# The first tiles transposed before their scale is known, and weight chunks issued by TensorE's use

### What does this kernel compute?

```python
h = jnp.maximum(_layernorm(x, axis=-1), 0.0)      # (x - mean) / sqrt(var + eps), then relu
...
q = x @ wq.T + bq            # layer 0: also k and v, 1024 x 1024 each
q2 = (q @ wiq.T + biq)       # also k2 and v2
...                          # masked attention with 16 heads
return out @ wo.T + bo
```

### What was edited?

Two parts. In the head, `u` is transposed as it is, without a scale. Its first half is made by VectorE and its second by ScalarE. The variance is put on a diagonal and multiplied by a matrix of ones, so that every partition holds the 96 variances as a row; its root and reciprocal are taken there, and the copy from PSUM to `h_t` becomes a product with it, in four pieces of two tiles. The last four transposes stand inside the first weight chunk. One warm-up matmul fewer is run.

In the loads, chunk n is issued when TensorE has used chunk n - 4 (n - 5 from chunk 12 on, n - 6 from chunk 20 on), and only chunk 3 still waits for a chunk to land.

```diff
+def ahead_of(n):
+    return 4 if n < 12 else 5 if n < 20 else RAW_RING
-WARM_UP = 10
+WARM_UP = 9
...
+        std_cols, rstd_cols = k_t[:, 0, :], k_t[:, 1, :]
+        all_ones = k_t[0:N, 2:4, :].rearrange("p a n -> p (a n)")[:, 0:P]
...
-                if n >= RAW_RING:
-                    old = LOADS[n - RAW_RING]
+                ahead = ahead_of(n)
+                if n >= ahead:
+                    old = LOADS[n - ahead]
...
-                if IN_FLIGHT <= n < len(WHOLE):
+                elif n >= IN_FLIGHT:
                     wait_raw(sp_, LOADS[n - IN_FLIGHT])
...
-            root(0)
+            act.wait_ge(ev("mv0"), 1)
+            act.activation(minus_mean[:, 0:1], mv[:, 0, 0:1], ACT.Copy, scale=-1.0).then_inc(ev("minus0"), 1)
+            act.wait_ge(ev("var_cols"), 1)
+            act.activation(std_cols, ps[:, 6, 0:N], ACT.Sqrt, bias=eps_t[:]).then_inc(ev("std0"), 1)
+            act.wait_ge(ev("minus0"), 1)
+            act.activation(u[:, HALF:D], xa[0:N, HALF:D], ACT.Relu, bias=minus_mean[:, 0:1]).then_inc(ev("h0_b"), 1)
             act.wait_ge(ev("row_in"), 16)
             act.activation(erow, erow_i, ACT.Copy).then_inc(ev("erow"), 1)
-            act.wait_ge(ev("tr_h"), 2)
-            act.wait_ge(ev("h_t"), 1)
-            act.activation(h_t[:, 4:8, :], ps[:, 3, 0:4 * N].rearrange("p (k n) -> p k n", k=4),
-                           ACT.Copy).then_inc(ev("h_t"), 1)
...
+            dve.memset(all_ones, 1.0).then_inc(ev("all_ones"), 1)
...
+            dve.tensor_scalar(a_s[:], ident[0:N, 0:N], mv[:, 0, 1:2], None, ALU.mult).then_inc(ev("var_diag"), 1)
+            dve.tensor_scalar(u[:, 0:HALF], xa[0:N, 0:HALF], mv[:, 0, 0:1], 0.0, ALU.subtract, ALU.max).then_inc(ev("h0_a"), 1)
+            dve.wait_ge(ev("std0"), 1)
+            link(dve.reciprocal(rstd_cols, std_cols))
+            def scaled_tiles(banks):
+                for b in banks:
+                    dve.wait_ge(ev("tr_h"), b + 1)
+                    dve.tensor_tensor(h_t[:, 2 * b:2 * b + 2, :], ps[:, 2 + b, 0:2 * N].rearrange("p (k n) -> p k n", k=2),
+                                      rstd_cols.unsqueeze(1).broadcast_to((P, 2, N)), ALU.mult).then_inc(ev("h_t"), 1)
+            scaled_tiles((0, 1))
             dve.wait_ge(consts, 1)
             link(dve.tensor_copy(iota[:], iota_i))
...
...
-            dve.wait_ge(ev("erow"), 1)
             one_hots(src_oh, 0)
+            scaled_tiles((2, 3))
             one_hots(dst_oh[:, :, 0, :], 1)
...
-            pe.wait_ge(ev("scale0"), 1)
...
+            pe.wait_ge(ev("all_ones"), 1)
+            pe.wait_ge(ev("var_diag"), 1)
+            mm(ps[:, 6, 0:N], all_ones, a_s[:], True, True).then_inc(ev("var_cols"), 1)
+            def transpose_h(banks):
+                for b in banks:
+                    for k in range(2):
+                        kt = 2 * b + k
+                        last = pe.transpose(ps[:, 2 + b, k * N:(k + 1) * N], u[:, kt * P:(kt + 1) * P], ident[0:N, 0:N])
+                    last.then_inc(ev("tr_h"), 1)
+            def late_tiles():
+                pe.wait_ge(ev("h0_b"), 1)
+                transpose_h((2, 3))
+            pe.wait_ge(ev("h0_a"), 1)
+            transpose_h((0, 1))
             pe.wait_ge(ev("h_t"), 1)
-            weights_stay("q", 0, h_t)
+            weights_stay("q", 0, h_t, late_tiles)
+            pe.wait_ge(ev("h_t"), 4)
             pe.wait_ge(ev("coef"), 1)
             pe.wait_ge(ev("erow"), 1)
```

More of the change, by code:

```diff
@@ L509, in _ @@
             aggregate(0, 2)
+            dve.wait_ge(ev("mv0"), 1)
+            dve.wait_ge(consts, 5)
+            dve.tensor_scalar(a_s[:], ident[0:N, 0:N], mv[:, 0, 1:2], None, ALU.mult).then_inc(ev("var_diag"), 1)
[8 more added lines that the diff above has]
+            scaled_tiles((0, 1))
             dve.wait_ge(consts, 1)
             link(dve.tensor_copy(iota[:], iota_i))
[L513 to L520, removed]
             def one_hots(oh, k):
@@ L524, in one_hots @@
                                   ALU.is_equal).then_inc(ev("onehots"), 1)
-            dve.wait_ge(ev("tr_h"), 1)
-            dve.tensor_copy(h_t[:, 0:4, :], ps[:, 2, 0:4 * N].rearrange("p (k n) -> p k n", k=4)).then_inc(ev("h_t"), 1)
             dve.wait_ge(ev("ecol_in"), 16)
@@ L696, in operands, with weights_stay @@
                 return [(zh, hi), (zh, lo), (zl, hi)]
-            def weights_stay(name, ci, z):
+            def weights_stay(name, ci, z, between=None):
                 c = (name, ci)
@@ L715, in weights_stay @@
                     for t in range(TPC):
+                        if t and between:
+                            between()
                         for ot in range(KT):
@@ L786, in _ @@
             weights_stay("q", 1, h_t)
-            pe.wait_ge(ev("h_t"), 2)
             for ci in range(2, CPL):
```

### Where does the old version spend its time?

One profiled execution on the slowest core, in us unless ns is written; L12 is line 12 of the kernel. 1 busy time (PEld: TensorE's weight loads), 2 busy tenths in 40 slices (PEclk: granted clock), 3 DMA queues, 4 the chain that ended last, 5 costly groups with the idle time before them and its releaser, 6 DMA issues.

```text
span 127.3 us, 4495 instructions
## 1 busy us (share of the span) xinstructions
PE 119.7 (94%) x2025; PEld 110.2 (87%) x2025; DVE 71.6 (56%) x146; ACT 47.1 (37%) x90; POOL 24.6 (19%) x55
## 2 busy tenths in 40 slices
PE   3999999999997999979999999999999999999990
PEld 3977999999997998968899999988798888788970
DVE  2678999803200303524923019789837799967741
ACT  4176800000000003400890639389942598007110
POOL 5028799800580000000072000000000000000000
PEclk9999999999999999999999999999999999999998
DMA  4999999999999999999779996899990000000004
GB/s 128 382 406 417 410 422 394 407 415 390 430 407 422 409 430 409 425 409 379 296 224 404 389 402 270 306 407 420 420 394 21 0 0 0 5 0 0 0 5 124
DMA packets 5853, 36.83 MB, mean 289 GB/s; under 512 B 1181, under 2 KB 1278, under 8 KB 1482
## 3 DMA queue, kind: packets, MB, share of 16 engines
q1 hardware_dynamic: 5138, 36.38, 71.1%
q10 hardware_dynamic: 696, 0.17, 0.7%
HBM read 36.15 MB, written 0.39 MB: 287 GB/s over the span
## 4 chain that ended last, share of the span: by engine, by line
PE 88%; DVE 4%; DMA 3%; issue 2%; ACT 1%; DVEq 0%
PE ps L684 85%; DMA xa<-x 3%; DVE stats L488 2%; PE ps L834 1%; DVE u L654 1%; PE ps L865 1%; DVE mv L492 1%; DVE xa L678 0%; PE ps L818 0%; DVE u L520 0%; DVE a_s L658 0%; DVE a_s L519 0%; ACT set_a_hi L359 0%; ACT w96t L426 0%; DVE rstd L496 0%
## 5 line engine op out<-in xcount | busy, mean ns | idle before, releaser
L684 PE MATMUL ps<-h_t,raw 128*64 128x96 f32 x768 | 33.0, 247 | 1.0 <-issue 1.0
L684 PEld LDWEIGHTS ps<-h_t,raw 128*64 128x64 f32 x768 | 32.0, 137 | 2.0 <-issue 1.8
L464 DVE TENSOR_TENSOR w_lo<-raw,w_hi 128x2048 fp32r<-128x2048 f32 (+1 forms) x11 | 22.4, 2090 | 0.0
L684 PE MATMUL ps<-k_t,raw 128*64 128x96 f32 x512 | 22.3, 247 | 0.0
L684 PEld LDWEIGHTS ps<-k_t,raw 128*64 128x64 f32 x512 | 21.6, 137 | 0.4 <-issue 0.2
L352 ACT ACTIVATE w_hi<-raw 128x2048 fp32r<-128x2048 f32 x10 | 18.7, 1907 | 6.5 <-DMA raw<-weights 6.5
L390 ACT ACTIVATE dsq<-deg 96x2 f32<-96x2 f32 x1 | 0.2, 204 | 34.2 <-DVE deg L580 34.2
L684 PE MATMUL ps<-q_t,raw 128*64 128x96 f32 x256 | 11.1, 247 | 0.7 <-issue 0.7
L684 PEld LDWEIGHTS ps<-q_t,raw 128*64 128x64 f32 x256 | 10.8, 137 | 0.9 <-issue 0.8
L684 PE MATMUL ps<-ident 128*128 128x128 f32 x38 | 7.1, 359 | 2.1 <-POOL digit L270 2.1
L400 ACT ACTIVATE arena<-arena,nmx 96x96 f32<-96x96 f32 x16 | 5.7, 361 | 8.5 <-DVE nmx L604 8.5
(11 more groups left out here) (148 smaller groups left out, 159.1 us busy)
## 6 DMA issues: line engine op xcount, KB each, us to landing
raw<-weights SPq DMA_DIRECT2D x34, 1024.0 KB, 7.4
xa<-x SPq DMA_DIRECT2D x1, 384.0 KB, 3.5
out<-xa SPq DMA_DIRECT2D x1, 288.0 KB, 2.6
out<-xa ACTq DMA_DIRECT2D x1, 96.0 KB, 2.1
xa<-bias_rows SPq DMA_DIRECT2D x2, 16.0 KB
bt<-bias_t ACTq DMA_DIRECT2D x1, 24.0 KB, 12.2
ecol_i<-edge_cols ACTq DMA_DIRECT2D x1, 18.0 KB, 3.5
arena<-edge_rows ACTq DMA_DIRECT2D x1, 12.0 KB
```

What stands on the lines that cost most here:

```text
L464: dve.tensor_tensor(w_lo[:, i % SPLIT_RING, s], raw[:, raw_slot(c), s], w_hi[:, i % SPLIT_RING, s].bitcast(f32), ALU.subtract)\
L684: return pe.matmul(o, l, r, start=start, stop=stop, skip_group_check=shared)
```

### How long did it take before?

| | before |
|---|---|
| time, median of 3 (lowest to highest) | 130.05 us (129.67 to 130.31) |
| the profiled execution's own time | 129.09 us |
| its span | 127.3 us |
| PE busy | 119.7 us (94%) |
| PE's weight loads busy | 110.2 us (87%) |
| DVE busy | 71.6 us (56%) |
| ACT busy | 47.1 us (37%) |
| POOL busy | 24.6 us (19%) |
| TensorE's share of the chain that ended last | 88% |
| HBM read | 36.15 MB |

### What was predicted before the run?

TensorE was taken to bound the kernel from its first projection matmul to nearly the end. From 130.05 us, 0.45 for the head and 0.75 for the loads were subtracted, giving 128.85, say 128.9 us, range 127.9 to 129.9.

### What happened to the run time?

Change in run time: +1.3%.

The change made the kernel slower. The median is 131.33 us (129.47 to 133.61, 14 executions) against 129.68 us for the kernel before (128.30 to 130.62, 14 executions) on the same chip. The ratio is 1.0129, 95% interval 1.0091 to 1.0168, which is 1.7 us. Ratios here compare undisturbed executions only, those within 1.5% of the fastest of the same kernel, so they can differ a little from the quotient of the medians. The profiled execution of the kernel after took 130.07 us against 129.09 in the one before, with a span of 128.2 us against 127.3; it shows 1 us of the loss.

A forecast was written before the change was run, and what follows sets the result against it.

The forecast's parts named there:

- TensorE bounds the kernel up to the end: Whole kernel: TensorE bounds from its first projection matmul at 8.54 us to nearly the end, so time saved reaches the end.
- The idle stretches of 0.70 and 0.81 us are instructions that come late behind weights: Middle of a chunk: two "issue" idle stretches, 1.5 us together, taken for TensorE's instructions arriving late behind queued weights.
- With the new order half of them comes back, 0.7 to 0.8 us: Weight loads: fewer weights queued should return half of the 1.5 us idle, 0.7 to 0.8 us; the least certain term.
- the relief that the forecast counted on: Weight loads: landing, a median of 7.4 us with three chunks in flight, should shrink with fewer.
- The head starts the first chunk 0.8 us earlier, less 0.4 us for four late transposes: Head: first matmul near 7.7 us, 0.8 earlier; four late transposes give back 0.4; net gain 0.4 to 0.5 us.
- The strongest way to slower: Weight loads: landing stays at 10.1 us, TensorE waits 1.9 us, time ends near 131.5; slower overall was given 0.07.

### Why was the prediction wrong?

**The main cause.** The kernel became 1.3% (1.7 us) slower, mostly because the new issue order of the weight chunks lets TensorE's own instructions arrive later; the matmuls and the weights are as before. With the new order alone, on the old head, the kernel took 130.47 us against 129.38, ratio 1.0094. With the same two orders and three quarters of the traffic of chunks 6 to 23 left out (which changes those products), the idle stretches in the middle of chunks vanished and the two orders took 126.42 and 126.23 us: the loss fell from 0.94% to 0.15%. In every trace at full traffic such a stretch ends 1.24 to 1.72 us after a 16 KB packet of the instruction queue (24 stretches), and that packet had started 3.4 to 4.9 us after TensorE entered the block of instructions ahead of it.

The Trainium skill says of this, in "Runtime: NRT & Kernel Launch", "Instruction fetch mechanics", that an engine's sequencer fetches its program in 16 KiB blocks through its own DMA queue while it executes, and that the cost of a block's boundary is "mostly hidden". The trace agrees on the blocks (16 packets, 0.26 MB). On the cost it agrees for most of them only: of twelve boundaries between 16 and 80 us in the trace of the kernel before, nine show no stretch, and the other three sum to 2.25 us.

**Point by point.**

- *TensorE bounds the kernel up to the end.* Right. From the first product with o to the end every full kernel takes 42.7 to 42.8 us, so whatever TensorE loses ahead of it reaches the end.
- *The idle stretches of 0.70 and 0.81 us are instructions that come late behind weights.* Right, and shown by leaving three quarters of the traffic of chunks 6 to 23 out: the idle stretches were gone and the kernel took 126.23 us for 129.02.
- *With the new order half of them comes back, 0.7 to 0.8 us.* This is the step that failed, and it failed in sign. It counted on fewer weights queued. The new rule gives that only early: in the two traces 2.5 chunks were on the way on average between 12 and 40 us, for 3.0 before, and the first idle stretch, which ended at 39.09 us before, is gone; but then it was 3.1 for 2.8 up to 60 us and 2.4 for 2.1 up to 85, and all three stretches lie there. What is held back early is still to be loaded later: with the wait for a landing kept and the shorter lead alone it was 2.5, 2.9 and 2.7. The median from issue to landing was 7.4 us before and after; the relief that the forecast counted on was not there. The listed "issue" idle of TensorE went from 1.7 to 2.0 us, with 0.80 us before the matmuls at 68.58 and 0.95 at 81.62. With one half of the new rule at a time, the shorter lead of four to six chunks gave ratio 1.0066 (1.0015 to 1.0118), and dropping the wait for a landing 1.0059 (1.0011 to 1.0107), the latter with only 1.002 as the quotient of the medians.
- *The head starts the first chunk 0.8 us earlier, less 0.4 us for four late transposes.* The second term was somewhat more: 0.48 us by the transposes' own stretch, 0.63 us counted over the whole first chunk (3.42 us for 2.79). The first was mis-sized: 0.09 us (2.45 us from the statistics to the first product, 2.54 before). The reciprocal was put at 0.2 us and took 0.75, since it went from 96 x 1 to 128 x 96 elements, which is 0.55 of the 0.7 us that were missed; the product with it was put at 0.35 us, and two took 0.62. In the profile the head is 0.38 us slower; with the new head alone the kernel took 129.75 us against 129.38, ratio 0.9962 (0.9912 to 1.0011), no difference that can be told.
- *The strongest way to slower: weights land too late for the shorter lead.* It did not happen. No idle stretch stands at the start of a chunk. The loss came from another side, one that the prediction had only as a gain.

**What stays open.** How far the number of queued chunks makes the instructions late. It has a part: of 96 instruction packets at full traffic, the 48 with at most two chunks on the way when TensorE entered the block started 2.5 us later on average, and 8 were followed by a stretch; the 48 with three or more started 3.2 us later, and 16 were. But it is not all, since dropping the landing wait alone left the listed "issue" at 1.5 us, and each of these traces is one execution. When the sequencer asks for a block is not recorded, only when the packet runs. The parts also don't add up exactly: 0.94% for the loads and nothing for the head against 1.29% for both, though the intervals allow it; by the medians of all executions it is 0.8% and 0.3% against 1.3%. Putting the landing wait back into the full change gave 1.0026 (0.9972 to 1.0080), with 1.008 as the quotient of the medians.

### What carries over to other kernels?

Idle time of TensorE marked "issue" in the middle of an unrolled stream of matmuls, without a wait there, is worth checking against the instruction packets of the trace; here it followed them and belonged to the weight traffic, and a new issue order cost about a per cent. Before counting on a shorter queue, count the transfers on the way under the new rule, stretch by stretch. Find out what there is to win by cutting the traffic and leaving the program alone, before tuning the order: here, with three quarters of the traffic of 18 chunks left out, that was 2%, and none of the orders tried was faster than the kernel before. When a scale is spread from a column to a whole tile, price each operation at its new size.

### What did the runs show of the hardware that was not expected?

- The scatter of the times seems to be contention too: 127.4 to 129.9 us for the kernel before (seven executions), and 126.16 to 126.40 beside it with a quarter of the traffic in 18 of the chunks (four executions).
- Between the end of an instruction packet and the next matmul lie 1.24 to 1.72 us, so a packet that has run is not yet work for TensorE. If the 16 packets carry the 2025 matmuls and as many weight loads, that is some 253 instructions each, and the idle stretches stand 126 to 128 matmuls apart; TensorE runs through that in about 5.5 us here (two chunks, 128 matmuls with their weight loads, in 5.50 us), and the packets of the kernel before follow one another at 4.9 to 6.2 us between 12 and 60 us.
- TensorE's pace in the head can fall when it stands between the warm-up and the first chunk. In the profiled execution of the new head alone TensorE was idle for 1.19 us, and the granted clock then fell to the lower of its two levels (1.2 GHz, 0.50). The timeline and then the windows (width, busy time and count of PE, PEld, DVE, ACT, POOL, granted clock, DMA share, GB/s):

```profile
8.61 2.69 PE L692 MATMUL ps<-h_t,raw 128*64 128x96 f32 x32 [1.19 <-DVE h_t L525]
```
```profile
8.00:9.00 1.00, 0.39 (x7) 0.39 (x8) 0.93 (x5) 1.00 (x1) 0.00 (x0) 0.90 1.03 412
9.00:10.00 1.00, 1.00 (x18) 1.00 (x16) 0.96 (x2) 0.98 (x2) 0.75 (x1) 0.50 1.00 404
```

  The 32 matmuls took 2.69 us where they take 1.54 at the full clock. A mean clock of 0.987 or less was seen in 8 of 34 executions with the new head (5 of 14 of the full change), and in none of 51 with the kernel before (0.996 or more); with only two chunks allowed in flight it was seen on the old head as well, in 3 of 4. It is not what made the full change slower: its fastest execution, 129.47 us, is one of the five, and the median of the nine others is still 131.07 us.
